# Attention phase of a two-layer decoder: another order of issue on all five engines

## What was changed

Every time in `AT` is replaced, and `PERIOD` is 470080 in place of 29380: sixteen times finer, the same length. Steps, waits, buffers, sizes and the number of instructions are the same; what differs is the order in which each engine (TensorE, VectorE, ScalarE, GpSimd and the queue of SyncE) takes its steps. The diff cut to the steps of the inverse, of the projections and of the context, and the period:

```diff
@@ -65,37 +65,40 @@
...
-          "rrow": (24793, 26292), "xnT": (26302, 26425), "xbo": (40779, 53534),
-          "kabp": (28348, 29233, 29657, 33508), "kab": (30667, 35226), "ab": (35518, 35562),
-          "ss": (30526, 34736), "arow": (38580, 39905), "rk": 38242, "kn": (41444, 41984),
-          "vp": (40069, 51603), "vT": (49602, 49695), "ktr": (45339, 48048), "kT": (43861, 44384),
-          "G": (48921, 50889), "D": (42456, 42675), "U": (47195, 48274), "B0p": (51928, 52984),
-          "B0": (50430, 50585), "U_out": (34715, 40342), "blocks_in": 57211, "W": (67778, 70427),
-          "invert": 60124, "inverse_out": 62289, "inverse_in": 63352, "A0p": (85539, 86024),
-          "A0": (84146, 84459), "B1p": (86184, 86390), "B1": (84631, 85234), "A1p": (86597, 87763),
-          "P": (87085, 87773), "op": (88111, 88203), "oT": (88282, 88814),
-          "wop": (88292, 88299, 88348, 88404), "x1": (89370, 90677), "load_ctx": (63835, 64449),
-          "cxm": (78161, 79464), "cxc": (82845, 88964), "ctr": (83217, 85786), "cT": (84164, 86325),
-          "tr": (88552, 88736, 89226, 90540), "stats1": (90861, 90962), "x1T": (89173, 89319),
-          "rstd1": 90530, "sc": (92344, 92357, 92377, 94680), "nmx": (94636, 98042), "nms": (96137, 96531),
-          "es": (93609, 93698), "etr": (96344, 98172), "rs": (100486, 100797), "eT": (99910, 101866),
-          "co": (99734, 101602, 106660, 106996), "x2": (101475, 104363), "stats2": (111227, 111616),
...
-          "q": (35520, 43793), "g": (35589, 45999), "sigmoid": 35300, "nb": 43726, "exp": 87266,
-          "mv0": (6660, 12455), "mv1": (91844, 93216), "mv2": (111885, 112152), "Zp0": (77809, 78717),
-          "Zp1": (81274, 81401), "Zp2": (83487, 83602), "Z0": (73256, 75567), "Z1": (79222, 79670),
-          "Z2": (83490, 84023), "Np0": (79085, 80555), "Np1": (81593, 82643), "Np2": (83781, 85162),
-          "N0": (77013, 78582), "N1": (83247, 83400), "N2": (84715, 84997), "NT0": (80618, 81036),
-          "NT1": (82648, 83399), "M0": (78913, 79139), "M1": (80293, 83433), "jp0": 54013, "jp1": 54118,
...
-    PERIOD = 29380
...
+          "rstd0": 217216, "rrow": (367660, 410732), "xnT": (379058, 454543), "xbo": (743836, 775172),
+          "kabp": (412473, 448871, 454744, 514025), "kab": (489878, 596284), "ab": (601463, 607285),
+          "ss": (449295, 501932), "arow": (731307, 732643), "rk": 561878, "kn": (634164, 639596),
+          "vp": (736150, 791822), "vT": (679304, 703963), "ktr": (755349, 756811), "kT": (665998, 678227),
+          "G": (781742, 784527), "D": (651114, 653015), "U": (718130, 725953), "B0p": (815264, 819899),
+          "B0": (808077, 821902), "U_out": (655514, 656438), "blocks_in": 884632, "W": (997696, 1155703),
+          "invert": 984310, "inverse_out": 1085791, "inverse_in": 1093531, "A0p": (1355445, 1363103),
+          "A0": (1369221, 1372006), "B1p": (1364370, 1364545), "B1": (1372117, 1378007),
+          "A1p": (1372152, 1373264), "P": (1420213, 1422431), "op": (1389355, 1389448),
+          "oT": (1423803, 1436798), "wop": (1392738, 1393210, 1393440, 1395068), "x1": (1439652, 1458677),
+          "load_ctx": (1120104, 1244694), "cxm": (1171271, 1293462), "cxc": (1237943, 1373464),
+          "ctr": (1345592, 1388916), "cT": (1344603, 1396141), "tr": (1400221, 1415223, 1458350, 1459748),
...
+          "sc": (1460571, 1466249, 1473641, 1494463), "nmx": (1545459, 1547252), "nms": (1460804, 1469801),
+          "es": (1528039, 1530390), "etr": (1658802, 1664035), "rs": (1628431, 1674161),
+          "eT": (1604039, 1605703), "co": (1681087, 1695732, 1717596, 1748401), "x2": (1656544, 1715634),
...
+          "quantise": 618194, "qp": (557580, 574666), "gp": (655226, 727774), "q": (620428, 665054),
+          "g": (630302, 662907), "sigmoid": 597041, "nb": 664852, "exp": 1397939, "mv0": (192582, 246201),
+          "mv1": (1466685, 1509941), "mv2": (1757325, 1768765), "Zp0": (1275984, 1276992),
+          "Zp1": (1291642, 1306981), "Zp2": (1348553, 1350702), "Z0": (1152617, 1166097),
+          "Z1": (1278555, 1288931), "Z2": (1345142, 1365121), "Np0": (1278537, 1285079),
+          "Np1": (1309845, 1310225), "Np2": (1351805, 1352129), "N0": (1219867, 1242736),
+          "N1": (1301969, 1310883), "N2": (1346857, 1352451), "NT0": (1285973, 1288909),
+          "NT1": (1337188, 1342169), "M0": (1207109, 1255562), "M1": (1297643, 1344065), "jp0": 847643,
...
+    PERIOD = 470080
```

More of the change, by code:

```diff
@@ L66, in phase_attention @@
     R3 = 3
-    AT = {"load_x": (726, 3083), "load_xT": (4764, 4625), "stats0": (678, 9346), "rstd0": 9158,
-          "rrow": (24793, 26292), "xnT": (26302, 26425), "xbo": (40779, 53534),
-          "kabp": (28348, 29233, 29657, 33508), "kab": (30667, 35226), "ab": (35518, 35562),
[4 rows of a table removed]
-          "invert": 60124, "inverse_out": 62289, "inverse_in": 63352, "A0p": (85539, 86024),
-          "A0": (84146, 84459), "B1p": (86184, 86390), "B1": (84631, 85234), "A1p": (86597, 87763),
-          "P": (87085, 87773), "op": (88111, 88203), "oT": (88282, 88814),
-          "wop": (88292, 88299, 88348, 88404), "x1": (89370, 90677), "load_ctx": (63835, 64449),
-          "cxm": (78161, 79464), "cxc": (82845, 88964), "ctr": (83217, 85786), "cT": (84164, 86325),
[5 rows of a table removed]
-          "load_w": 117683, "kept": 38450, "quantise": 39606, "qp": (37593, 37954), "gp": (36005, 37494),
[12 rows of a table removed]
-    PERIOD = 29380
+    AT = {"load_x": (51284, 143271), "load_xT": (147908, 180340), "stats0": (135900, 183915),
+          "rstd0": 217216, "rrow": (367660, 410732), "xnT": (379058, 454543), "xbo": (743836, 775172),
+          "kabp": (412473, 448871, 454744, 514025), "kab": (489878, 596284), "ab": (601463, 607285),
[4 rows of a table added]
+          "invert": 984310, "inverse_out": 1085791, "inverse_in": 1093531, "A0p": (1355445, 1363103),
[3 rows of a table added]
+          "load_ctx": (1120104, 1244694), "cxm": (1171271, 1293462), "cxc": (1237943, 1373464),
+          "ctr": (1345592, 1388916), "cT": (1344603, 1396141), "tr": (1400221, 1415223, 1458350, 1459748),
+          "stats1": (1441386, 1461474), "x1T": (1427442, 1442086), "rstd1": 1458753,
+          "sc": (1460571, 1466249, 1473641, 1494463), "nmx": (1545459, 1547252), "nms": (1460804, 1469801),
[3 rows of a table added]
+          "peak": (2258085, 2511674), "store": (1830736, 1996324), "load_w": 1366600, "kept": 683877,
[14 rows of a table added]
+    PERIOD = 470080
     with ExitStack() as ctx:
```

## The program it belongs to

```python
q = x @ Wq + bq
kr = x @ Wk + bk
k = kr / jnp.maximum(jnp.linalg.norm(kr, axis=-1, keepdims=True), 1e-12)
v = x @ Wv + bv
alpha = jax.nn.sigmoid(x @ Wa + ba)
beta = jax.nn.sigmoid(x @ Wb + bb)
gate = jax.nn.sigmoid(x @ Wg + bg)
def step(S, inp):
    q_t, k_t, v_t, a_t, b_t, g_t = inp
    Sk = jnp.einsum('bij,bj->bi', S, k_t)
    ...
    S_new = a * (S - b * (Sk[:, :, None] * k_t[:, None, :])) + b * (v_t[:, :, None] * k_t[:, None, :])
    o = jnp.einsum('bi,bij->bj', q_t, S_new) * g_t
    return (S_new, o)
...
x = x + _L0_attn_ref(_layernorm(x, axis=-1), ...)
x = x + _L0_xattn_ref(_layernorm(x, axis=-1), ctx_1024)   # softmax(x ctx^T) ctx
x = x + _L0_ffn_ref(_layernorm(x, axis=-1), ...)          # scale from the maximum over the whole batch
...
```

## The kernel as it stood

| | |
|---|---|
| measured, median of 3 runs | 1649.84 us (1649.33 to 1650.55) |
| profiled execution | 1656.53 us, span 1654.4 us on the slowest core |
| spans of the 8 cores | 1630.4 to 1654.4 us |
| busy, TensorE matmul | 1461.0 us (88%) |
| busy, VectorE / ScalarE / GpSimd | 1231.8 / 912.2 / 834.8 us |
| largest group, projections of q, g, v (L1105) | 195.1 us, x768 |

### One profiled run, no edit

The page is one execution under the profiler, slowest core; times in us unless marked ns, Lnnn a source line. Parts: engine busy times, 40 slices in busy tenths (PEclk is TensorE's granted clock), DMA queues, the critical chain, the costliest instruction groups (busy, mean ns, idle before and its releaser), DMA issues. The chain is left out here.

```text
span 1654.4 us, 31663 instructions; the slowest of 8 cores (1630.4 to 1654.4 us)
## 1 busy us (share of the span) xinstructions
PE 1461.0 (88%) x9640; PEld 1165.3 (70%) x9640; DVE 1231.8 (74%) x3490; ACT 912.2 (55%) x2378; POOL 834.8 (50%) x1749
## 2 busy tenths in 40 slices
PE   5699999989999999999999969999858788885887
PEld 5598888878888888888888734444436666663675
DVE  4376778868788787778786558989877877773796
ACT  2355555546565656556555558989734455543342
POOL 3565667666767676767666246797411111110121
PEclk9688899999999999999999979999968999997698
DMA  4134434343333333333331146223010111001010
GB/s 106 49 103 126 134 92 114 109 116 100 107 88 96 95 91 96 90 107 96 101 87 53 62 143 188 78 77 102 28 44 7 47 55 58 7 20 35 18 50 32
DMA packets 206721, 132.68 MB, mean 80 GB/s; under 512 B 67938, under 2 KB 204042, under 8 KB 206554
## 3 DMA queue, kind: packets, MB, share of 16 engines
q1 hardware_dynamic: 204890, 129.81, 27.3%
q10 hardware_dynamic: 1664, 0.86, 0.2%
HBM read 89.65 MB, written 40.98 MB: 79 GB/s over the span
## 5 line engine op out<-in xcount | busy, mean ns | idle before, releaser
L1105 PE MATMUL a_f<-a_xT,a_Wqgv 128*128 128x256 f32 x768 | 195.1, 392 | 0.0
L1105 PEld LDWEIGHTS a_f<-a_xT,a_Wqgv 128*128 128x128 f32 x768 | 139.4, 195 | 18.9 <-issue 4.5
L835 DVE BATCH_NORM_STATS2 a_stats<-a_x 128x6 f32<-128x256 f32 x384 | 136.2, 410 | 16.6 <-DMA a_x<-in_x 16.6
L570 POOL TENSOR_TENSOR a_Xb<-a_Xb,a_outer 32x14 f32<-32x14 f32 (+6 forms) x448 | 114.4, 255 | 35.1
L566 POOL TENSOR_TENSOR a_outer<-a_Xb,a_Gb 32x14 f32<-32x14 f32 (+6 forms) x448 | 113.2, 253 | 35.3
L1574 PE MATMUL b_g<-b_xT,k_wg 128*128 128x512 bf16 (+1 forms) x384 | 115.9, 384 | 14.2 <-DVE b_h L1527 13.3
L1527 DVE SCALAR_TENSOR_TENSOR b_h<-b_u,b_su,b_si 128x512 f32<-128x512 f32 (+1 forms) x128 | 92.7, 740 | 33.4 <-ACT b_si L1477 21.9
L590 POOL TENSOR_SCALAR a_cxc<-a_cx,a_cxm 77x256 f32<-77x256 f32 x64 | 59.4, 929 | 114.8 <-ACT a_cxc L772 114.8
L1514 DVE TENSOR_REDUCE b_parts<-b_h 128x1 f32<-128x1024 f32 x96 | 115.6, 1206 | 0.0
L1574 PE MATMUL b_u<-b_xT,k_wu 128*128 128x512 bf16 (+1 forms) x384 | 115.1, 381 | 0.0
L926 DVE COPY_PREDICATED a_N<-a_pairs,a_h 128x128 f32<-128x128 int32 x192 | 57.3, 298 | 74.4 <-PE a_h L1172 74.1
(11 more groups left out here) (374 smaller groups left out, 4390.8 us busy)
## 6 DMA issues: line engine op xcount, KB each, us to landing
a_x<-in_x SPq DMA_DIRECT2D x64, 256.0 KB, 3.7
a_xT<-in_xT SPq DMA_DIRECT2D x64, 256.0 KB, 3.5
xn_scratch<-a_xno SPq DMA_DIRECT2D x64, 256.0 KB, 2.2
b_x<-xn_scratch SPq DMA_DIRECT2D x21, 512.0 KB, 4.0
a_U_rows<-a_U SPq DMA_DIRECT2D x64, 128.0 KB, 2.0
a_N<-a_N_rows SPq DMA_DIRECT2D x32, 256.0 KB, 2.9
h_scratch<-b_h SPq DMA_DIRECT2D x8, 768.0 KB, 6.9
k_first<-xn_scratch SPq DMA_DIRECT2D x11, 512.0 KB, 4.1
```

Source lines behind the costliest of these rows:

```text
L570: pool.tensor_tensor(Xb[:, 0:r, r + 1:BLK], Xb[:, 0:r, r + 1:BLK], part, ALU.add).then_inc(s_X if r == BLK - 2 else s_inv, 1)
L835: dve.bn_stats(stats[n][p][:, t, :], x[s][:, t, :]).then_inc(s_st[n], 1)
L1105: last = pe.matmul(bank[:, at:at + T], Wqgv[:, m, k, :], xT[s][:, k, :], start=k == 0, stop=k == ND - 1)
```

## A guess before measuring

TensorE, busy 26.41 us of a 27 us stretch holding about one unit, was taken to set the pace. From 1649.8 us, plus 14 for the read-outs, minus 3 in the fill, came 1661 us, range 1628 to 1686.

## Timing with the edit

New time over old: 0.9912, so faster.

The new order is faster by 0.9%, some 14.5 us. Over the comparable runs the ratio to the kernel before is 0.9912, with a 95% interval of 0.9888 to 0.9936; the runs behind it took 1633.65 and 1637.67 us, against 1649.33 to 1651.07 us before. The median of all four runs with the new order, 1664.99 us, isn't used, since two of them were disturbed by a lower granted clock on whole dies.

A forecast was written before the change was run, and what follows sets the result against it.

The forecast's parts named there:

- TensorE is busy 26.4 of 27 us, so at most 0.6 us a unit can go: Mid attention phase: TensorE sets the pace, only its idle remainder can go, a ceiling of some 19 us over 32 units.
- The last hop: Each unit, from A1p to the read-out: 1.35 us before, only about 1.0 us covered in the new order, adding about 0.3.
- the second read-out: Each unit's second read-out, which follows VectorE: some 0.15 us more; with the 0.3 before it, 0.45 times 32 is 14 us.
- The wait for alpha stays: TensorE's wait for alpha, 4.7 us in all, stays because the sigmoid table load behind the exponentials is still ahead of it.
- The fill gains 3 us: Fill, 14.3 us wait for the turned inverse: unit 1's Gram products move ahead of it, worth about 3 us.
- The other side: Earlier transfers and VectorE results halve the named waits and small hop gaps, saving 15 us: 1635 us; chance of faster 0.36.

## Review

### Why the prediction was wrong

**The main cause.** The engines take their steps in order, so an engine that stands at a transfer that hasn't landed holds everything behind it. In the old order two such waits reached TensorE. GpSimd waited for the Gram blocks (the 16 by 16 blocks that it inverts) to come back from DRAM, 25.5 us in 30 units on one core, and behind that inversion stand the rsqrt, the scaled maxima, the exponentials, the sigmoid and alpha. And VectorE took the statistics of a new x ahead of the residual sum, for which TensorE then waited. The new order puts spare time between each landing and its use: the reload of the blocks took 2.1 us from issue to landing in both kernels (medians; 1.95 to 4.81 before, 1.93 to 3.87 after), but GpSimd started 0.05 us behind the landing before and 1.4 us behind it after (medians of 256 on eight cores). Over all cores the wait for the blocks fell from 209 to 0.2 us, that for x from 58 to 26, and TensorE's for the residual sum from 50 to 0. A unit late in the phase (15 to 27), where no weights are loaded beside it, then takes 26.8 to 26.9 us on every core, where it took 26.2 to 28.5. An interval here runs from one unit's read-out (the last product of its recurrence) to the next one's. The new order's best unit is 0.6 us longer than the old one's; it wins because it nearly always has its best unit. From the first read-out to the last the mean core took 841.0 us instead of 852.2, the slowest 844.3 instead of 863.6, and the kernel 0.9912 of the time before.

One late landing, followed through the kernel before (GpSimd, ScalarE, then TensorE, core 3; the first unit's read-out is at 643.48, the second's at 669.92):

```profile
648.73 0.60 POOL L574 COPY a_XbT<-a_Xb 32x256 f32<-32x256 f32 x1
649.58 1.04 POOL L533 TENSOR_TENSOR a_rstd<-a_rstd,a_half 128x4 f32<-128x4 f32 x1
...
666.99 0.29 POOL L560 MEMSET a_Xb<- 32x16 f32 x1 [1.71 <-DMA a_Xb<-a_U_rows]
676.67 0.60 POOL L574 COPY a_XbT<-a_Xb 32x256 f32<-32x256 f32 x1
677.52 1.04 POOL L533 TENSOR_TENSOR a_rstd<-a_rstd,a_half 128x4 f32<-128x4 f32 x1
```

```profile
678.86 0.42 ACT L793 ACTIVATE a_es<-a_g,a_nms,a_rstd 128x77 f32<-128x77 f32 x1 [1.56 <-POOL a_nms L598]
```

```profile
643.48 0.39 PE L1210 MATMUL a_h<-a_Pm,a_kn 128*128 128x128 f32 x2
...
654.28 0.29 PE L1087 MATMUL a_f<-k_ident,a_ab 128*128 128x128 f32 x1
...
669.92 0.39 PE L1210 MATMUL a_h<-a_Pm,a_kn 128*128 128x128 f32 x2
...
679.82 0.44 PE L1258 MATMUL a_g<-k_ident,a_es 128*77 128x128 f32 x2 [1.04 <-ACT a_es L793]
...
682.22 0.29 PE L1087 MATMUL a_f<-k_ident,a_ab 128*128 128x128 f32 x1 [0.23 <-ACT a_ab L688]
...
698.32 0.38 PE L1210 MATMUL a_h<-a_Pm,a_kn 128*128 128x128 f32 x2
```

In the first unit the inversion's last copy starts 5.25 us after the read-out and the alpha products at 10.80; in the second, after a wait of 1.71 us for the blocks, 6.75 and 12.30. The 1.50 us arrive whole at alpha: ScalarE stands 1.56 us in front of the exponentials, and TensorE 1.04 us in front of their transposes and 0.23 in front of alpha. The interval is 28.40 us after 26.44, so 0.46 us of the 1.96 lie elsewhere in the unit. The kernel after, same core:

```profile
666.66 0.12 POOL L563 MEMSET a_Xb<- 32x16 f32 x1
676.29 0.60 POOL L577 COPY a_XbT<-a_Xb 32x256 f32<-32x256 f32 x1
677.14 1.04 POOL L536 TENSOR_TENSOR a_rstd<-a_rstd,a_half 128x4 f32<-128x4 f32 x1
```

The inversion has no wait for the blocks in front of it; over sixteen units it starts 22.40 to 22.86 us after the read-out, against 22.26 to 24.15 before.

The runs bear this out in part directly. With four of fourteen row steps of the inversion left out, which makes it 2.8 us shorter, the old order took 0.9932 of its time and its late units 26.36 us instead of 26.93; the same in the new order left the intervals as they were (1634.8 and 1640.1 us, against 1633.65 and 1637.67). With the statistics of x moved ahead of the landing in the new order, the time rose to 1.027 of the kernel before. In the early units (1 to 12), where weights are loaded too and most of the gain lies (12 times 0.75 us, against 13 times 0.10 in units 15 to 27), neither landing alone explains it: with the statistics of x taken later they took 27.91 us and with the shorter inversion 27.88, where the old order took 27.99 and, in two executions in which only the fill differed, 28.09 and 28.17. With both they took 27.47, and with the new order 27.24. So one landing out of the way brought nothing that is clear of this spread, and both together half a microsecond a unit; these are single executions of eight cores each. How the rest divides is open, and no run brought the whole gain into the old order by the landings alone: with both out of the way its time was 0.9961 of that before, and its best unit was 0.6 us longer by the later statistics.

**Step by step.**

- *TensorE is busy 26.4 of 27 us, so at most 0.6 us a unit can go.* The window was one good unit, and too little to read a bound from. Over 100 to 900 us TensorE had 30 us of idle time on the core where it was most and 17 where it was least, and the kernel waits for its slowest core; after the change it is 10 to 14. Core 5 lost 20 of its 30 us of idle time; the measured gain of 14.5 us still lies under the 19 that this step allowed. The rows of core 5, before and after (busy us of TensorE first, its granted clock third from the end):

```profile
100.00:900.00 800.00, 770.07 (x5204) 679.53 (x5205) 626.39 (x1994) 453.92 (x1587) 537.47 (x1339) 1.00 0.37 100
```

```profile
100.00:900.00 800.00, 789.56 (x5327) 697.50 (x5326) 632.77 (x2022) 469.42 (x1615) 542.24 (x1356) 1.00 0.37 101
```

Nor does a share near 1 mean that nothing is lost: the same matmuls fill 26.39 us of an interval of 26.44 in the old order's good unit, and 26.54 us of one of 26.83 in the new order, so they are shown busy for longer in the longer interval. The Trainium skill, "Perfetto Trace Analysis", section "Identifying the Most-Contended Engine", says that the matmul busy share is no good measure of how near TensorE is to its limit, since pipelined matmuls look smaller in the trace, and this trace agrees: the busy time of one unit's matmuls differs by 0.15 us between the two orders, and the share of the span is 88% before and after.
- *The last hop, from the A1 product to the read-out, loses cover and costs 0.3 us, the second read-out 0.15, together 14 us.* This is the step that failed and gave the wrong sign. The hop took 1.40 us instead of 1.35, and the second read-out came 0.70 us after the first instead of 0.67, so 0.08 us a unit in place of 0.45. VectorE's two products between them already set the length of that hop before and after (core 1 before, core 3 after; 4 products of 0.35 us for two batches):

```profile
504.33 1.41 DVE L938 SCALAR_TENSOR_TENSOR a_Pm<-a_h,a_ab,a_Dc 128x256 f32<-128x256 f32 x4 [0.26 <-PE a_h L1203]
```

```profile
509.20 1.39 DVE L941 SCALAR_TENSOR_TENSOR a_Pm<-a_h,a_ab,a_Dc 128x256 f32<-128x256 f32 x4 [0.62 <-PE a_h L1206]
```

A lost cover only costs if the whole cycle gets longer. The least interval did grow, by 0.6 us a unit, which is more than the 0.45 forecast; but it didn't grow at this hop, and where in the cycle it did is open. What the sum left out is what outweighs it: the waits for landings on GpSimd and VectorE (209 and 58 us over the cores before, 0.2 and 26 after). The mean early interval stood 1.8 us above the least one before and stands 0.4 us above it after.
- *The wait for alpha stays.* It fell, from 4.7 to 1.0 us on the core that was read, and from 46 to 6.5 us over the eight. The alpha products now start 10.9 us after the read-out in every quiet unit of core 3, where they started at 10.80 in the old order's good unit and at 12.30 in the one with the late landing.
- *The fill gains 3 us.* It gained 0.4 (first read-out at 71.3 and 70.9 us). TensorE's wait shrank from 14.3 to 12.4 us, but it ends with the landing of the inverse, and that came at 56.0 to 58.7 us before and at 56.9 to 60.4 after. With only unit 1's Gram products and second projection of v put in front of that wait in the old order the ratio was 0.9981, with 1 inside its interval, and the new order with these put back behind the wait kept a ratio of 0.9910.
- *The other side: early landings halve the waits, 1635 us.* That was what happened, and it had been given 0.36: 0.9912 of the time before is 1635.7 us, and TensorE's named waits between 70 and 900 us fell from 21 to 9 us on the mean core. That the time comes out so close is in part luck, as the 0.6 us by which the best interval grew wasn't in that sum. The waits of the engines that feed TensorE, and the unequal intervals of the cores, weren't read.

A rival was the clock. In the profile before, two cores had TensorE at a mean granted clock of 0.81, so partly at the lower of its levels of 1.2 and 2.4 GHz, for over 100 us after the fill's wait, and no core had that in the profile after. With 26 extra matmuls in the old order, which kept TensorE busy through that wait, it had 0.93 to 1.00 there and about full clock from then on, and the time was 0.9991 (0.996 to 1.0021) of that before. So the clock has no part in the gain that these runs can show.

### What to carry to other kernels

In a software pipeline over in-order engines, look at the interval from unit to unit on every core, not at busy shares: an order whose best interval is longer but whose landings all have slack beats one with a better best that it seldom meets, and most of all on the slowest core. Follow each wait for a transfer on a feeding engine to what stands behind it in that engine's queue, and judge a changed gap by the whole cycle. Be careful with single pieces of such an order: the new order's early Gram products put alone into the old one cost 3.5%, and the old order's early statistics of x put alone into the new one cost 3.6% (1.027 against 0.9912 of the kernel before).

### What the runs showed of the hardware

The landing times vary within one execution of one program: in the kernel before, the same reload of the Gram blocks took 1.95 to 4.81 us from issue to landing (median 2.15; over 2.5 us in 73 of 256), and GpSimd's wait for it was 1.71 us in one unit of core 3 and 0.72 in the next, and up to 3.5 us on core 1. The Trainium skill, "DMA: Bandwidth & Descriptors", section "Latency and other measured facts", gives the latency of an HBM access as 0.2 us on average and 2 us at high load; no run here separates that latency from the queueing.

The clock after an idle stretch differs by core: after the same wait of about 14 us in the fill, two cores of the kernel before stood at a mean of 0.81 until 200 us, while cores 3 and 6 had 1.00 from 80 to 200 us, and with 26 matmuls in the wait no core fell below 0.93 from 40 to 60 us. The two cores took 30.1 to 31.5 us in each of the first four units, where the others mostly took 26 to 28, and still the kernel's time was the same without it: the slowest core then took 860.9 us from the first read-out to the last, against 863.6.
